# VectorE's first product of a two-product kernel: mask sums and finals in another order, block form from the fourth pair of output tiles on

## The chip, the cores and the metric

The kernel runs on the 8 cores of one Trainium2 chip, every core with the same program on its own 1024 of the 8192 tokens. No data goes between cores. The metric is device time in microseconds of the slowest core, the median of several runs. Engines are named as in the profile: PE (TensorE), DVE (VectorE), ACT (ScalarE), POOL (GpSimd, which only issues loads here) and SP (which issues stores).

## The reference, cut to what matters

```
x   = data                                          # 8192 x 4096
m   = block_sum_32x32(mask) > 0                     # one bit for each 32x32 block of the weight
x1  = x + layernorm(x) @ (weight * m).T             # the first product, masked
out = x1 + layernorm(x1) @ W_base.T + b_base        # the second product
         + 2 * sum over the top 2 experts e of p_e * (layernorm(x1) @ A_e.T) @ B_e.T
```

Everything is laid with features on the partitions, so an output tile is 128 features by 1024 tokens. Both layernorms are folded in behind the product: a column of ones in the moving operand gives the column sums of the weight (`colsum`, `cs1`, `cs2`), and `nbc` (minus the mean) and `rbc` (one over the deviation) are applied on the way out.

## The kernel before

A weight tile n is the 128 output features `tile_of(n)`, 4096 inputs wide, so it has 32 k tiles (kt) of 128. Tiles 2p and 2p+1 are a pair p: output features of the upper and of the lower half. Per tile POOL loads the mask (1 MB as bf16, from int32) into one of two slots `MK`, and the weights into one of four slots `W`, all through one queue, in the order of `prog_pool` (L298).

**Mask.** DVE sums the mask of a tile in five halving steps (`reduce_mask`, L463 to L472), PE sums across partitions with a small matmul (`block_sums`, L863 to L874, semaphore sRed from DVE, sBd back), DVE compares with zero (`compare`) and multiplies the weight tile in place (`mask_weights` or `multiply`, sMk). A mask slot is loaded again when its sum is done, a weight slot when its last matmul is.

**Plain tiles.** Tiles 0 to 7 (`NW` = 8, `PW` = 4) are multiplied plainly: 32 kt x 3 matmuls of 344 columns (`mm3`, L857; the loop L936). DVE takes a tile out of PSUM into `tt_`, a part of `fb` (`evict1_psum`, L532, sEv), multiplies by `rbc` and adds x (`evict1_sum`, L537 and L538), which makes the tile of X1 (sX1). The block sum of tile n + 1 stands within tile n, at kt 22 or 25, at kt 8 in tile 7, and that of tile 9 at kt 28 of tile 7.

**Block pairs.** Pairs 4 to 15 (L981 to L1064) use a 2x2 block form on the inputs kt = k0 to 15 and their partners kt + 16, with k0 = `k_first(p)` = max(6, p - 2). It needs seven block products instead of eight for them; the inputs below k0 are multiplied plainly. It needs sums of blocks of the weight (`masked_sums`, L613, sMs, and `masked_sum4`, L626, sM4) and four sums of blocks of x, made once (`x_sums` 1 to 4, L636, sTx; each is one step of 4096 and one of 1024 elements). They lie in rows of X1 that are written only later. With `duo_mm` a step of 516 columns goes as two matmuls of 258 into two banks (L969, L970), with `duo_data` as two of 256 (L974, L975), with `one_mm` as one of 512 (L979). In PE's order a pair is: part of product 2 (16 steps; mA12), product 1 (16 - k0 steps into banks 0 and 1, which must be free: mAf; mP1), the rest of product 2 (mP2), u2 on the masked sums (needs sMs, mP1c, and in pair 4 sTx 8; mU2), product 5 (mP5), `block_sums(2p + 2)`, the rest of c22 (2 k0 steps; mD), two sets of statistics (`stat_x1`), u3 (mU3), product 3 with `block_sums(2p + 3)` after its 16th step (mP3), and c21 (mP4). ACT copies the running sums of banks 0, 1 and 4 to `fb` in between (L398 to L406: mP1c, mU2c, mP5c, mU3c) and makes the squares of X1 tiles.

**DVE in a block pair** (L672 to L715), one step after another: reduce mask 2p + 2; `masked_sum4`; c11 (L681, L683, L654, L655); compare and multiply tile 2p + 2; reduce mask 2p + 3; two adds to c22 (L692, L695); compare and multiply tile 2p + 3; masked sums of pair p + 1; c12 (L702, L704 and its final); wait for mP4; L708 and L710, the first step of the finals of c21 and c22, which free banks 0 and 1 (mAf); the finals (`x1_part`, L654 and L655, a multiply and an add for each quarter). A helper `own` puts a semaphore and a wait behind a step whose result the next one reads.

DVE, ACT and PE each work strictly through their own list; only semaphores tie them. Behind pair 15 come the LoRA product (L1071) and the second product in block form on all inputs (L1087), which the change does not touch.

## Time and profile before

| | before |
|---|---|
| median of 3 runs | 952.55 us (951.05 to 953.67) |
| the profiled execution | 951.23 us, span of its slowest core 949.7 us |
| spans of the 8 cores | 946.7 to 949.7 us |
| mean granted clock of TensorE, by core | 0.993 to 0.996 of full |
| busy: PE / DVE / ACT / POOL | 889.5 / 652.5 / 141.0 / 83.9 us |
| first product, pairs 4 to 15 | 189.3 to 522.0 us |

A row of the trace gives the start and the length of an instruction on one engine, in us from the start of the span; in square brackets stands the idle time ahead of it and what ended it. Matmuls overlap: the spacing of their starts, not their length, says what one costs. The same holds for DVE, where a step can start a little before the one ahead of it ends.

### The profile page before, as it was taken

The numbers are of one execution on the slowest core, as the hardware profiler recorded it, in microseconds if no ns is written. First come the engines' busy times: TensorE is split into PE (matmuls) and PEld (weight loads), VectorE is DVE, ScalarE is ACT, GpSimd is POOL, SyncE is SP. The second block draws the span as 40 slices with busy tenths as digits, with TensorE's granted clock in tenths as the row PEclk, the third lists the DMA queues.
The fourth block names the chain that finished last, engine by engine and source line by source line (L and its number), as shares of the span: only waits on it lengthen the run. The fifth ranks groups of instructions, "written<-read, shape, count | busy, mean of one in ns | idle before, by whom it ended". The sixth has DMA issues, their size and how long they took to land.

```text
span 949.7 us, 16817 instructions; the slowest of 8 cores (946.7 to 949.7 us)
## 1 busy us (share of the span) xinstructions
PE 889.5 (94%) x6656; PEld 628.9 (66%) x6714; DVE 652.5 (69%) x879; ACT 141.0 (15%) x192; POOL 83.9 (9%) x123
## 2 busy tenths in 40 slices
PE   0659899999999999999999999999999999999998
PEld 0225566667676666676666777777777777777776
DVE  4013688899888888888873999665565666655665
ACT  0643000011111111111111220111110000101110
POOL 5200111000110111001000000000000000000000
PEclk9989999999999999999999999999999999999999
DMA  9999999999999999999943617666777766666641
GB/s 136 166 165 160 167 172 173 163 171 169 151 145 153 154 156 155 165 152 163 142 90 63 108 18 156 124 130 135 136 137 137 137 123 119 121 121 120 125 120 48
DMA packets 43117, 129.31 MB, mean 136 GB/s; under 512 B 2976, under 2 KB 7584, under 8 KB 43040
## 3 DMA queue, kind: packets, MB, share of 16 engines
q0 software_dynamic: 31344, 111.16, 73.5%
q1 hardware_dynamic: 11696, 17.08, 5.3%
q8 instruction: 54, 0.88, 0.4%
q14 instruction: 23, 0.19, 0.1%
HBM read 222.60 MB, written 16.78 MB: 252 GB/s over the span
## 4 chain that ended last, share of the span: by engine, by line
PE 72%; DVE 11%; DMA 6%; issue 5%; another core or an unknown queue 4%; DVEq 0%; POOL 0%; POOLq 0%
PE pbanks L979 21%; PE pbanks L970 14%; PE pbanks L969 14%; PE pbanks L974 8%; PE pbanks L975 7%; PE pbanks L859 7%; DMA W<-w_in 6%; DVE MK L466 2%; DVE fb L654 1%; DVE W L608 1%; DVE MK L467 1%; PE pbanks L879 1%; DVE W L497 1%; DVE MK L468 1%
## 5 line engine op out<-in xcount | busy, mean ns | idle before, releaser
L969 PE MATMUL pbanks<-X,W 128*128 128x258 bf16 x1096 | 245.0, 271 | 4.1 <-DVE fb L710 3.4
L970 PE MATMUL pbanks<-X,W 128*128 128x258 bf16 x1096 | 245.1, 274 | 0.0
L979 PE MATMUL pbanks<-X,W 128*128 128x512 bf16 x720 | 164.0, 379 | 1.5
L859 PE MATMUL pbanks<-X,W 128*128 128x344 bf16 x864 | 135.4, 315 | 20.2 <-DMA X<-xt_in 17.4
L974 PE MATMUL pbanks<-X,W 128*128 128x256 bf16 x632 | 141.1, 273 | 0.0
L975 PE MATMUL pbanks<-X,W 128*128 128x256 bf16 x632 | 141.0, 273 | 0.0
L859 PEld LDWEIGHTS pbanks<-X,W 128*128 128x128 bf16 x864 | 83.6, 99 | 68.1 <-issue 27.5
L979 PEld LDWEIGHTS pbanks<-X,W 128*128 128x128 bf16 x748 | 72.1, 98 | 78.8
L969 PEld LDWEIGHTS pbanks<-X,W 128*128 128x128 bf16 x1096 | 107.4, 98 | 20.2 <-issue 5.4
L970 PEld LDWEIGHTS pbanks<-X,W 128*128 128x128 bf16 x1096 | 104.9, 96 | 16.0
L466 DVE TENSOR_TENSOR MK<-MK 128x2048 bf16<-128x2048 bf16 x32 | 39.1, 1220 | 58.0 <-DMA MK<-mk_in 58.0
L974 PEld LDWEIGHTS pbanks<-X,W 128*128 128x128 bf16 x632 | 61.8, 98 | 16.7 <-issue 5.1
L388 ACT ACTIVATE fb<-X 128x1024 bf16<-128x1024 bf16 x32 | 33.7, 1054 | 245.6 <-DVE X L655 162.4
L975 PEld LDWEIGHTS pbanks<-X,W 128*128 128x128 bf16 x632 | 61.9, 98 | 11.6
L587 DVE TENSOR_TENSOR MK<-W 128x2048 bf16<-128x2048 bf16 x16 | 19.6, 1225 | 69.2 <-DMA W<-w_in 69.2
L970 PE MATMUL pbanks<-X,MK 128*128 128x258 bf16 x256 | 57.7, 274 | 0.0
L969 PE MATMUL pbanks<-X,MK 128*128 128x258 bf16 x256 | 57.7, 272 | 0.0
L356 POOL DMA_DIRECT2D W<-w_in x32 | 22.8, 714 | 384.8 <-PE pbanks L979 294.0
L979 PE MATMUL pbanks<-X,MK 128*128 128x512 bf16 x240 | 54.4, 379 | 0.9
L608 DVE TENSOR_TENSOR W<-W,mb 128x4096 bf16<-128x4096 bf16 x22 | 50.4, 2293 | 3.8 <-DVE mb L602 3.8
L302 POOL DMA_DIRECT2D MK<-mk_in x32 | 23.0, 719 | 319.5 <-DVE ms L472 316.0
L787 DVE TENSOR_TENSOR fb<-fb,pbanks 128x516 f32<-128x516 f32 x16 | 11.1, 692 | 50.7 <-PE pbanks L975 50.7
(199 smaller groups left out, 1032.6 us busy)
## 6 DMA issues: line engine op xcount, KB each, us to landing
W<-w_in POOLq DMA_DIRECT2D x32, 1056.0 KB, 13.0
MK<-mk_in POOLq DMA_DIRECT2D x32, 1024.0 KB, 12.4
W<-w_in POOLq DMA_DIRECT2D x30, 1024.0 KB, 16.9
yt_out<-fb SPq DMA_DIRECT2D x40, 256.0 KB, 8.4
X<-xt_in POOLq DMA_DIRECT2D x16, 512.0 KB, 37.6
yt_out<-XE SPq DMA_DIRECT2D x23, 256.0 KB, 11.7
W<-w_in POOLq DMA_DIRECT2D x8, 256.0 KB, 51.5
W<-a_in POOLq DMA_DIRECT2D x1, 1024.0 KB, 8.9
```

The lines of the kernel that those rows point to most:

```text
L302: g.dma_start(MK[:, n % 2, :], mk_in[tile_of(n)], max_dma_last_dim=8192).then_inc(sM[n % 2], 16)
L356: g.dma_start(W[:, i % NWB, :], w2_in[j // 2 + HT * (j % 2)], max_dma_last_dim=8448).then_inc(sW[i % NWB], 16)
L388: a.activation(sq[:, n % 2, :], X1[:, tile_of(n), 0:T], AF.Square).then_inc(sQ1, 1)
L466: own(v.tensor_tensor(m[:, 0:2048], m[:, 0:2048], m[:, 2048:4096], op=ALU.add))
L587: own(v.tensor_tensor(S1, a21, a22, op=ALU.add))
L608: v.tensor_tensor(w4, w4, mb[:, n % 2, :].rearrange("p (k j) -> p k j", j=4).unsqueeze(2) .broadcast_to([128, NT, 32, 4]), op=ALU.mult).th ...
L859: ins = t.matmul(piece(slot, c), lhs(i, kt), src[:, kt, PC * c:PC * (c + 1)], start=start, stop=stop, skip_group_check=True)
L969: t.matmul(bank(acc[0])[:, 0:EC], lw, row[:, 0:EC], start=start, stop=stop, skip_group_check=True)
L970: return t.matmul(bank(acc[1])[:, 0:EC], lw, row[:, TH // 2:TH // 2 + EC], start=start, stop=stop, skip_group_check=True)
L974: t.matmul(bank(acc[0])[:, 0:TH // 2], lw, row[:, 0:TH // 2], start=start, stop=stop, skip_group_check=True)
L975: return t.matmul(bank(acc[1])[:, 0:TH // 2], lw, row[:, TH // 2:TH], start=start, stop=stop, skip_group_check=True)
L979: return t.matmul(bank(acc), lw, row, start=start, stop=stop, skip_group_check=True)
```

## The change

`PW` goes from 4 to 3 (`NW` from 8 to 6), so pair 3 is in block form too, and every place that hangs on it moves: `x_sums(2)` goes from the loop's second round to its last one (n = 5), `x_sums(3)` and `x_sums(4)` go behind the masked sums of pair 3 and the finals of tile 5. PE's waits for the x sums are split (4 ahead of u2, 6 ahead of u3, 8 ahead of c21).

On DVE the pair's steps are laid side by side. `fold_mask` does one halving step of a mask; between its steps stand steps of the finals. All finals of c21, c22 and c12 of pair p - 1 go to the head of round p, behind mP4. The second compare and multiply follow the first one directly, and the adds of c22 come behind them, among the masked sums. `mark` and `need` take the place of `own`: the wait stands where the result is read. ACT makes the squares of two tiles one place later, and its copy of product 1 waits for mQf, a new semaphore (c12's column sums used). The last plain tile's eviction goes to `uu_` instead of `tt_`.

```diff
-PW = 4
+PW = 3
@@ prog_scalar
             for p in range(PW, HT):
                 m = p - PW + 1
-                squares(2 * p - 2)
                 a.wait_ge(mP1, m)
                 if p == PW:
-                    a.wait_ge(sX1, NW)
+                    a.wait_ge(sX1, NW - 1)
+                else:
+                    a.wait_ge(mQf, m - 1)
                 a.activation(halves(m11), duo(0, 1), AF.Copy).then_inc(mP1c, 1)
                 a.wait_ge(mU2, m)
                 a.wait_ge(sX1, 2 * p)
                 a.activation(halves(mu2), duo(0, 1), AF.Copy).then_inc(mU2c, 1)
-                squares(2 * p - 1)
+                squares(2 * p - 2)
                 a.wait_ge(mP5, m)
                 a.activation(m12, bank(4), AF.Copy).then_inc(mP5c, 1)
+                squares(2 * p - 1)
@@ prog_vector, evict1_psum and evict1_sum
+                to = uu_ if n == NW - 1 else tt_
@@ the plain rounds
-                if n < 7:
-                    x_sums(n - 2)
+                if n == 3:
+                    x_sums(1)
+                if n == NW - 1:
+                    x_sums(2)
+            evict1_psum(NW - 1)
             mask_weights(NW + 1)
-            evict1_psum(NW - 1)
             masked_sums(PW)
             evict1_sum(NW - 1)
+            x_sums(3)
+            x_sums(4)
@@ the block rounds, new
+            for p in range(PW, HT + 1):
+                m, q = p - PW + 1, p - 1
+                tail, body, ahead = p > PW, p < HT, p < HT - 1
+                if tail:
+                    v.wait_ge(mP4, m - 1)
+                    v.scalar_tensor_tensor(m22, nbc[:, H2], cs2, m22, op0=ALU.mult, op1=ALU.add)
+                    v.wait_ge(mCf, m - 1)
+                    v.scalar_tensor_tensor(halves(m21), ...).then_inc(mAf, 1)
+                    v.scalar_tensor_tensor(m12, nbc[:, H2], cs1, m12, op0=ALU.mult, op1=ALU.add).then_inc(mQf, 1)
+                if ahead:
+                    f = fold_mask(2 * p + 2, 2048)
+                if tail:
+                    v.wait_ge(mAf, m - 1)
+                    r21 = times_rbc(m21, H1, same)
+                    r22 = times_rbc(m22, H2, same)
...
+                if ahead:
+                    compare(2 * p + 2)
...
+                    multiply(2 * p + 2)
+                    compare(2 * p + 3)
+                    multiply(2 * p + 3)
@@ prog_tensor
-                    if n >= 2 and kt == (25 if n == 2 else 22 if n < 7 else 8):
+                    if n >= 2 and kt == (25 if n == 2 else 22 if n < NW - 1 else 8):
                         block_sums(n + 1)
-                    if n == NW - 1 and kt == 28:
+                    if n == NW - 1 and kt == 30:
                         block_sums(NW + 1)
@@ the block pairs
                 if p == PW:
-                    t.wait_ge(sTx, 8)
+                    t.wait_ge(sTx, 4)
...
+                if p == PW:
+                    t.wait_ge(sTx, 6)
...
+                if p == PW:
+                    t.wait_ge(sTx, 8)
```

The order on DVE behind the last plain tile's multiply, before (this is tile 9; L622 to L624 are the masked sums of pair 4, L537 and L538 the finals of tile 7, L466 to L472 the reduction of mask 10):

```order
L622 TENSOR_TENSOR SB<-W 128x1280 [waits weight_tile_masked]
L623 TENSOR_TENSOR SB<-SB,W 128x1280 [waits vector_own_chain]
L624 TENSOR_TENSOR W<-W 128x1280
L537 TENSOR_TENSOR fb<-fb,rbc 128x1024 [waits first_product_psum_free]
L538 TENSOR_TENSOR X_44<-fb,X 128x1024 [waits vector_own_chain]
L466 TENSOR_TENSOR MK<-MK 128x2048 [waits mask_slot0_landed]
L467 TENSOR_TENSOR MK<-MK 128x1024 [waits vector_own_chain]
L468 TENSOR_TENSOR MK<-MK 128x512 [waits vector_own_chain]
L469 TENSOR_TENSOR MK<-MK 128x256 [waits vector_own_chain]
L472 TENSOR_TENSOR ms<-MK 128x128 [waits vector_own_chain,mask_blocks_summed]
```

and after (L643 to L645 are the masked sums of pair 3, L561 and L562 the finals of tile 5, L668 and L671 the third and fourth sum of x, L483 and L481 the folds of mask 8):

```order
L562 TENSOR_TENSOR X_44<-fb,X 128x1024 [waits vector_own_chain]
L668 TENSOR_TENSOR X_44<-X 128x8x512
L668 TENSOR_TENSOR XE<-X 128x2x512
L671 TENSOR_TENSOR X_44<-X,X_44 128x8x512 [waits x_block_sums_ready]
L671 TENSOR_TENSOR XE<-X,XE 128x2x512 [waits x_block_sums_ready]
L483 TENSOR_TENSOR MK<-MK 128x2048 [waits mask_slot0_landed]
L483 TENSOR_TENSOR MK<-MK 128x1024 [waits vector_own_chain]
L483 TENSOR_TENSOR MK<-MK 128x512 [waits vector_own_chain]
L652 TENSOR_TENSOR W<-W,SB 128x1280 [waits masked_a12_read,masked_weight_sums_ready]
L483 TENSOR_TENSOR MK<-MK 128x256 [waits vector_own_chain]
L740 TENSOR_TENSOR fb<-fb,pbanks 128x516 [waits masked_product2_done,masked_product1_copied]
L481 TENSOR_TENSOR ms<-MK 128x128 [waits vector_own_chain,mask_blocks_summed]
```

The third and fourth sum of x stand between the last finals and the mask sum now, and steps of the first block round stand between the folds.

The order on PE in the first block round, before (pair 4; L979 on SB and XE is product 5, L873 the block sum of mask 10, L979 on W the rest of c22, L879 the statistics):

```order
L979 MATMUL pbanks<-X_44,SB 128x512 x8
L979 MATMUL pbanks<-XE,SB 128x512 x2
L873 MATMUL pbanks<-ms,bdb 128x128 [waits mask_tile_summed,weight_tile_masked]
L979 MATMUL pbanks<-X,W 128x512 x12
L879 MATMUL pbanks<-X_44,wrs 32x512 [waits x1_squares_ready]
```

and after (pair 3; L1054 is the single matmul, L948 the block sum, here of mask 8, L954 the statistics):

```order
L1054 MATMUL pbanks<-X_44,SB 128x512 x8
L1054 MATMUL pbanks<-XE,SB 128x512 x2
L948 MATMUL pbanks<-ms,bdb 128x128 [waits mask_tile_summed,weight_tile_masked]
L1054 MATMUL pbanks<-X,W 128x512 x12
L954 MATMUL pbanks<-X_44,wrs 32x512 [waits x1_squares_ready]
```

The place within the pair is the same; the pair is another, and with it the mask that must have been summed.

The order on DVE at the end of a pair and the head of the next, before (pair 4 to pair 5; L708 and L710 free banks 0 and 1):

```order
L704 SCALAR_TENSOR_TENSOR fb<-nbc,fb 128x512 [waits masked_c12_bank_free]
L654 TENSOR_TENSOR fb<-fb,rbc 128x512 [waits vector_own_chain]
L655 TENSOR_TENSOR X_44<-fb,X 128x512 [waits vector_own_chain]
L708 SCALAR_TENSOR_TENSOR fb<-nbc,pbanks 128x512 [waits masked_c21_done]
L710 SCALAR_TENSOR_TENSOR fb<-nbc,pbanks,fb 128x512
L654 TENSOR_TENSOR fb<-fb,rbc 128x512 [waits masked_c21_banks_free]
L655 TENSOR_TENSOR X_44<-fb,X 128x512 [waits vector_own_chain]
L654 TENSOR_TENSOR fb<-fb,rbc 128x512
L655 TENSOR_TENSOR X_44<-fb,X 128x512 [waits vector_own_chain]
L466 TENSOR_TENSOR MK<-MK 128x2048 [waits mask_slot0_landed]
L467 TENSOR_TENSOR MK<-MK 128x1024 [waits vector_own_chain]
L468 TENSOR_TENSOR MK<-MK 128x512 [waits vector_own_chain]
```

and after (pair 3 to pair 4; L706, L708 and L710 are the same steps and c12's, L675 and L678 the multiply and the add of the finals):

```order
L706 SCALAR_TENSOR_TENSOR fb<-nbc,pbanks,fb 128x512 [waits masked_c21_done]
L708 SCALAR_TENSOR_TENSOR fb<-nbc,pbanks 128x512 [waits masked_c12_bank_free]
L710 SCALAR_TENSOR_TENSOR fb<-nbc,fb 128x512
L483 TENSOR_TENSOR MK<-MK 128x2048 [waits mask_slot0_landed]
L675 TENSOR_TENSOR fb<-fb,rbc 128x512 [waits masked_c21_banks_free]
L675 TENSOR_TENSOR fb<-fb,rbc 128x512
L675 TENSOR_TENSOR fb<-fb,rbc 128x512 [waits masked_column_sums_of_upper_tile_used]
L483 TENSOR_TENSOR MK<-MK 128x1024 [waits vector_own_chain]
L678 TENSOR_TENSOR X_44<-fb,X 128x512 [waits vector_own_chain] x3
L483 TENSOR_TENSOR MK<-MK 128x512 [waits vector_own_chain]
L652 TENSOR_TENSOR W<-W,SB 128x1280 [waits masked_a12_read,masked_weight_sums_ready]
L483 TENSOR_TENSOR MK<-MK 128x256 [waits vector_own_chain]
```

The finals of c12 stood ahead of the wait for c21 and stand behind it now, and the folds of the mask stand among the finals instead of behind them.

## Rows read from the trace of the kernel before

**Rows 1.** The page: head, and section 1 (busy time, share of the span, instructions).
```profile
span 949.7 us, 16817 instructions; the slowest of 8 cores (946.7 to 949.7 us)
...
PE 889.5 (94%) x6656; PEld 628.9 (66%) x6714; DVE 652.5 (69%) x879; ACT 141.0 (15%) x192; POOL 83.9 (9%) x123
```

**Rows 2.** The waits of PE, whole span (us in total, times, longest us).
```profile
PE pbanks L969 <- DVE fb L710: 3.4, 4, 0.9
```

**Rows 3.** PE in order of time (start us, us, engine line op names shapes, count).
```profile
139.88 13.29 PE L859 MATMUL pbanks<-X,W 128*128 128x344 bf16 x90
...
187.94 0.22 PE L873 MATMUL pbanks<-ms,bdb 128*128 128x128 bf16 x1 [1.80 <-DVE ms L472]
...
189.30 0.27 PE L969 MATMUL pbanks<-X,W 128*128 128x258 bf16 x1
...
249.64 0.27 PE L969 MATMUL pbanks<-X,W 128*128 128x258 bf16 x1 [0.90 <-DVE fb L710]
...
249.87 0.27 PE L969 MATMUL pbanks<-X,W 128*128 128x258 bf16 x1
...
344.98 3.40 PE L979 MATMUL pbanks<-X,W 128*128 128x512 bf16 x15
...
521.96 0.74 PE L859 MATMUL pbanks<-X,W 128*128 128x344 bf16 x4
```

**Rows 4.** ACT in order of time: the copy of the second u2 sum (L401) of three pairs.
```profile
283.39 0.60 ACT L401 ACTIVATE fb<-pbanks 128x516 f32<-128x516 f32 x1 [3.00 <-PE pbanks L970]
...
311.06 0.60 ACT L401 ACTIVATE fb<-pbanks 128x516 f32<-128x516 f32 x1 [3.00 <-PE pbanks L970]
...
337.44 0.60 ACT L401 ACTIVATE fb<-pbanks 128x516 f32<-128x516 f32 x1 [3.00 <-PE pbanks L970]
```

**Rows 5.** DVE in order of time, plain tiles and the last of them.
```profile
146.72 2.28 DVE L644 TENSOR_TENSOR X<-X,X 128x4096 bf16<-128x4096 bf16 x1
...
149.53 1.28 DVE L532 SCALAR_TENSOR_TENSOR fb<-nbc,pbanks 128x1032 f32<-128x1032 f32 x1
...
150.92 1.23 DVE L537 TENSOR_TENSOR fb<-fb,rbc 128x1024 f32<-128x1024 f32 x1
...
154.93 0.29 DVE L494 TENSOR_SCALAR mb<-pbanks 128x128 bf16<-128x128 f32 x1 [1.46 <-PE pbanks L873]
...
157.60 1.22 DVE L466 TENSOR_TENSOR MK<-MK 128x2048 bf16<-128x2048 bf16 x1
...
160.86 2.28 DVE L647 TENSOR_TENSOR X<-X 128x4096 bf16<-128x4096 bf16 x1
...
187.36 0.23 DVE L472 TENSOR_TENSOR ms<-MK 128x128 bf16<-128x128 bf16 x1 [0.17 <-DVE MK L469]
```

**Rows 6.** DVE in order of time, the end of the first block pair.
```profile
212.43 2.29 DVE L608 TENSOR_TENSOR W<-W,mb 128x4096 bf16<-128x4096 bf16 x1 [0.17 <-DVE mb L602]
...
214.97 0.83 DVE L622 TENSOR_TENSOR SB<-W 128x1280 bf16<-128x1280 bf16 x1 [0.24 <-DVE W L608]
...
217.38 0.68 DVE L702 TENSOR_TENSOR fb<-fb,pbanks 128x512 f32<-128x512 f32 x1
...
219.01 0.69 DVE L654 TENSOR_TENSOR fb<-fb,rbc 128x512 f32<-128x512 f32 x1
...
219.81 0.69 DVE L655 TENSOR_TENSOR X<-fb,X 128x512 bf16<-128x512 f32 x1
...
220.42 0.75 DVE L708 SCALAR_TENSOR_TENSOR fb<-nbc,pbanks 128x512 f32<-128x512 f32 x1
```

**Rows 7.** The load of tile 7's mask alone: its issue and its time to landing.
```profile
L302 POOL DMA_DIRECT2D MK<-mk_in x1: 716/716/716, 134.9 to 134.9; - x1
...
DMA to landing us min/median/max: 20.3/20.3/20.3
```

**Rows 8.** The load of tile 7's weights, issued 0.7 us behind it: time to landing.
```profile
DMA to landing us min/median/max: 26.2/26.2/26.2
```

**Rows 9.** One stretch: us, busy PE, PEld, DVE, ACT, POOL; PEclk, DMA share, GB/s.
```profile
66.00:72.00 6.00, 5.34 (x21) 2.16 (x23) 0.62 (x3) 4.00 (x4) 1.43 (x2) 0.50 1.04 154
```

116 lines of the change are left out of this document (81 added, 35 removed).

## The prediction

> **What bounds the kernel now.** I read the page first, then the waits of PE, then PE and DVE in order of time. PE is busy 94% of the span and DVE 69% [rows 1], so a gain has to come out of work or idle time of PE. The page's mean hides a stage, though. In the block stage of the first product PE waits four times for the release of banks 0 and 1 (L710), 3.4 us in all [rows 2]. The mark L401 of pairs 7 and 8 stands 27.67 us apart, but that of pairs 8 and 9 only 26.38 us [rows 4]. PE's own work for a pair with k0 = 6 comes out of two spacings: a 512-wide matmul takes 0.216 us ((3.40 - 0.38) / 14) and a 258-wide one 0.11, so two of them 0.222 [rows 3]. Such a pair has 44 single 512s, 74 twins (twins of 256 counted like those of 258), about 0.6 us of statistics and block sums: 9.5 + 16.4 + 0.6 = 26.54 us. From mark to mark, pair 8 to 9 holds 117 of these instead of 118, which gives 26.3 against 26.38 seen. So pairs 4 to 8 pay 1.1 us each to DVE, which never rests there; later pairs are bound by PE within some tenths.
>
> **The marks.** Pair 4 starts at 189.30 [rows 3]. Pair 9 starts 41 twins (9.1 us) and a hand-over ahead of its L401 at 337.44 [rows 4], at 328.2. The LoRA product starts at 521.96 [rows 3]. Behind that the code is the same. So there are three stretches to cost: up to the start of pair 4, pairs 4 to 8 (138.9 us now), pairs 9 to 15 (193.8 us now).
>
> **Pair 3 in block form, PE's side.** Tile 6 and 7 as plain tiles cost 2 x 96 x 0.146 (13.29 us for 90 [rows 3]) = 28.0 us plus 0.6; as a block pair 26.54. That is 2 us of work saved. It also needs tile 7's weights, the four block sums of x and the masked sums about 9 us earlier.
>
> **Pair 3, DVE's side.** Here I lay the new order against the clock of the trace. The second block sum of x (2.81 us, from 146.72 to 149.53 [rows 5]) is moved back, so DVE would start on mask 7 at 157.60 - 2.81 - 1.46 (its wait for a block sum just before) = 153.3, but that mask lands only at 134.9 + 20.3 = 155.2 [rows 7]. The reduction takes 3.26 us (157.60 to 160.86 [rows 5]): 158.5. PE reaches the block sum, at kt 30 of tile 5, at 143.8 + 93 x 0.146 + 0.6 = 158.0 (143.8 is the end of tile 4, 27 matmuls behind 139.88 [rows 3]). A block sum starts 0.35 us behind its DVE row (187.59 to 187.94 [rows 3, 5]), so tile 5 ends, and pair 3 starts, at 159.2. From there:
> DVE: block sum 2 of x, 2.8 (161.3); eviction of tile 5, 1.28 (162.6); compare and multiply of tile 7, about half a us and 2.54 (212.43 to 214.97 [rows 6]; 165.6; the weights land at 135.6 + 26.2 = 161.8 [rows 8], so they are no bound); masked sums, 2.41 (168.0 [rows 6]); finals of tile 5, 2.5 (170.5); block sums 3 and 4 of x, 5.6 (176.1); mask 8 folded to 128 among masked_sum4 and the first add, 3.3 + 0.8 + 0.6 less what overlaps, 4.2 (180.3).
> PE: product 1, 2.2 (161.4); wait for the eviction until 162.8, **1.35**; 22 twins (167.7); wait for the masked sums until 168.1, **0.4**; u2 and product 5, 4.4 (172.5); and now the block sum of mask 8, which stands right behind product 5 in PE's order and can't start before 180.6: **8.1 us idle**. Everything of PE is queued behind it: the rest of c22, the statistics, u3, product 3 and 4. In the kernel before, the four x sums lay under plain tiles, and the first block sum that stands in the middle of a block pair was ready before PE came to it.
>
> **The clock.** Before 66.3 us PE had stood idle for 6.7 us, and in the 6 us behind that its granted clock was 0.50, the lower level of 1.2 GHz [rows 9]. An idle time of 8 us should bring the same. Half of 6 us, 3.0, is the upper bound of the loss, nothing the lower; I take 2.5, since in that row PE wasn't busy all the time. The Trainium skill, TensorE: Matmul & The Clock Gate, section on the HAM clock gate, says that the array runs at 1.2 GHz after idleness and gets 2.4 GHz only by activity; the row agrees.
> Sum: pair 4 starts at 159.2 + 26.54 + 1.35 + 0.4 + 8.1 + 2.5 = 198.1, that is **8.8 us later** than now.
>
> **Pairs 4 to 8.** Now DVE's steps lie beside steps that they don't depend on. A step that needs the one before it starts 0.80 us after it where its time is 0.69 (219.01 to 219.81), one that doesn't 0.61 (219.81 to 220.42) [rows 6]: 0.19 us less, for some 20 steps a pair. Does PE run freely then? All finals of a pair go behind its last product. Counted from the end of that: DVE gets there 0.9 us late at most (from PE's second block sum it needs 0.4 for the hand-over, 2.7 for compare and multiply and 4.0 for six sums of 0.61 to 0.74, 7.1 us, and PE has 6 singles and 22 twins left, 6.2 us). Banks 0 and 1 come free 1.5 us later, at 2.4, and PE wants them after 16 twins, 3.55: the 0.9 us wait at 249.64 [rows 3] goes. Next the mask must be summed: nine 512-wide f32 steps, 3 x 0.75 + 6 x 0.69; the folds, 2.84; masked_sum4 0.82; the add 0.68; less 14 overlaps of 0.08: 9.6 us. With 0.9 and 0.35 that is 10.85, and PE wants it at 42 x 0.222 + 10 x 0.216 = 11.5. Margin 0.65 us; no other wait is late. So 5 x 26.54 = 132.7 us, **6.2 us less**. The loads hold: a pair needs four, and masks and weights of tile 7 landed 6.6 us apart [rows 7, 8], so 26.4 at that pace; this is close, but DVE wants masks only 2 us into a pair and weights 14 us into it, and the stall of pair 3 has let them run ahead. The weights of tile 10 and 11, issued only when products 3 and 4 of pair 3 are done, come ahead of their multiply (tile 10's near 207, an estimate at that pace, against 213).
> The Trainium skill, VectorE: DVE Perf Modes, section on the DRAIN you can't avoid, says that a chain of Vector operations takes the same with and without semaphores. By that the weaving would give back nothing, and the sum would keep all 8.8 us; rows 6 speak against it, so it is a rival below.
>
> **Pairs 9 to 15.** PE's own work grows by 0.216 us a step of k0: 191.7 us. But the time ahead of the block sum shrinks with k0 (at k0 = 12, pair 14, to 36 x 0.222 + 4 x 0.216 = 8.9 us), while DVE needs 0.27 + 9.6 - 0.4 + 0.35 = 9.8: a new wait of 0.9 there, 0.6 at pair 13, 0.2 at pair 12. 193.4 against 193.8: **0.4 us less**.
>
> **The rest.** The last plain tile's finals in the other half of fb let ACT copy product 1 before they are done; that is no term by itself, since the wait for the masked sums ends later. The squares on ACT move behind the u2 copy; their statistics are wanted 4 us later, so this costs nothing. In pair 15 the finals of three quarters end some 0.1 us later than now, under the LoRA product.
>
> **Sum.** 8.8 - 6.2 - 0.4 = +2.2 us on the profiled execution's 951.23: 953.4. That execution lies 1.3 us below the median of the runs (952.55), so the forecast for the median is **954.7 us**. All times below are such medians.
>
> **Rivals.** (1) *The clock doesn't fall*, or is back at once: 2.5 us less, 952.2. For it: the idle time comes at another phase than that at 60 us, and work starts at full density behind it. 0.13. (2) *No long wait in pair 3*: mask 8 would have to be summed by 172.5. It lands about 6 us behind tile 7's weights, near 168 (an estimate at the pace of rows 7 and 8), so the data allows it, but DVE's queue is in order and 7.8 us of its work stand ahead. 952.55 - 8.4 = 944. This is how it ends clearly faster; also if half the steps of DVE there were cheaper than the rows. 0.12. (3) *DVE stays the bound in the block stage*: the second multiply of each pair now stands behind PE's second block sum with 7.1 us of chain behind it, and the mask sum behind nine finals. From 0.65 us more per pair than I count, PE waits at the block sum of every pair; if a step costs the same whatever stands between, the pair stays at the 27.67 us of rows 4 and the later ones as they are, and the time is 952.55 + 8.8 = 961.3. That is what the Trainium skill's rule on semaphores, named above, would do here. For it: about 30 more wait instructions between short steps. Against it: the spacings of rows 6. It costs 3 to 9 us more than now. 0.18.
>
> **How the numbers follow.** Forecast case 0.57, rivals 0.13, 0.12, 0.18. A difference within 0.3% (2.9 us) can't be told from none. The forecast's +2.2 has an error of some 1.5 us (clock, reach of the first waits), so I put 0.12 of its 0.57 beyond +2.9. Slower: 0.12 + 0.18 = 0.30; same: 0.45 + 0.13 = 0.58; faster 0.12. The range goes from 949.5 (rival 1 with every wait at its lower end) to 960.0, which takes in about half of rival 3 and leaves out rival 2.
>
> **What would show it.** A wait of PE for the row that sums mask 8 (L481), about 8 us long, near 173 us, with a clock of 0.50 behind it; the start of pair 4 near 198; L969's wait for the finals gone and L401's successor 26.5 us apart in pairs 4 to 8; small waits for L481 in pairs 12 to 14. A period of 27 us or more would make me wrong on the weaving, a wait of under 4 us near 173 wrong on DVE's order.

## The result and the profile after

| | before | after |
|---|---|---|
| median of 16 runs each | 952.66 us | 954.08 us |
| ratio, with its 95% interval | | 1.0019 (1.0010 to 1.0028) |
| the profiled execution | 951.23 us | 954.04 us |
| spans of the 8 cores | 946.7 to 949.7 us | 948.6 to 952.5 us |
| mean granted clock of TensorE, by core | 0.993 to 0.996 | 0.986 to 0.991 |
| start of the LoRA product | 521.96 | 524.52 |

The change costs about 1.8 us of 952.5, a difference that is small but clear of none by the interval (1.0010 at the least), and within the 0.3% named in the prediction. In some executions the cores of one die run at a lower granted clock and take longer; the ratios and the means over cores leave these out, and where a profiled execution is of that kind the rows are of a core of the other die. Section 1 of the page of the kernel after stands beside [rows 1]:

```profile
PE 892.2 (94%) x6714; PEld 629.6 (66%) x6714; DVE 640.1 (67%) x893; ACT 141.9 (15%) x196; POOL 84.1 (9%) x123
```

It tells nearly nothing: PE busy 94% as before. The waits of PE in the kernel after (us in total, times, longest us), to be held against [rows 2], do:

```profile
PE pbanks L948 <- DVE ms L481: 8.1, 2, 7.6
```

The 3.4 us of waiting for the finals have no row any more. In their place stands one wait of 7.6 us for the block sum of a mask. PE in order of time shows where it lies (start us, us, line, names, shapes, count, idle time ahead):

```profile
159.47 0.27 PE L1044 MATMUL pbanks<-X,W 128*128 128x258 bf16 x1
...
162.87 0.27 PE L1044 MATMUL pbanks<-X,W 128*128 128x258 bf16 x1 [1.02 <-DVE fb L555]
...
168.35 0.27 PE L1044 MATMUL pbanks<-X,SB 128*128 128x258 bf16 x1 [0.44 <-DVE W L645]
...
180.46 0.27 PE L948 MATMUL pbanks<-ms,bdb 128*128 128x128 bf16 x1 [7.57 <-DVE ms L481]
180.51 5.21 PE L1054 MATMUL pbanks<-X,W 128*128 128x512 bf16 x12
185.66 0.39 PE L954 MATMUL pbanks<-X,wrs 128*32 128x512 bf16 x2
...
198.05 0.27 PE L1044 MATMUL pbanks<-X,W 128*128 128x258 bf16 x1
...
212.26 0.39 PE L954 MATMUL pbanks<-X,wrs 128*32 128x512 bf16 x2
...
524.52 1.04 PE L934 MATMUL pbanks<-X,W 128*128 128x344 bf16 x6
```

Pair 3 starts at 159.47 and pair 4 at 198.05. The block sum of mask 8 follows 7.57 us behind the last matmul of product 5. The 12 singles behind it take 185.66 - 180.51 = 5.15 us, where 12 x 0.216 = 2.6 is their price: PE works at half its rate. From the first statistics (185.66) to those of pair 4 (212.26) it is 26.60 us, a pair without a wait, so the loss is over at 185.66. What DVE did meanwhile, in order of time:

```profile
167.91 1.22 DVE L561 TENSOR_TENSOR fb<-fb,rbc 128x1024 f32<-128x1024 f32 x1
...
170.37 2.29 DVE L668 TENSOR_TENSOR X<-X 128x4096 bf16<-128x4096 bf16 x1
...
173.17 2.29 DVE L671 TENSOR_TENSOR X<-X,X 128x4096 bf16<-128x4096 bf16 x1
...
175.98 2.54 DVE L483 TENSOR_TENSOR MK<-MK 128x2048 bf16<-128x2048 bf16 x3
...
179.98 0.22 DVE L481 TENSOR_TENSOR ms<-MK 128x128 bf16<-128x128 bf16 x1
```

DVE never rests here. From 167.91 to 175.98 it works on the finals of tile 5 and the x sums 3 and 4, and only then begins to fold the mask that PE waits for. The clock over the same time (us, busy PE, PEld, DVE, ACT, POOL; PEclk, DMA share, GB/s):

```profile
174.00:175.00 1.00, 0.00 (x0) 0.00 (x0) 1.00 (x1) 0.53 (x1) 0.00 (x0) 1.00 1.13 160
175.00:176.00 1.00, 0.00 (x0) 0.00 (x0) 1.00 (x3) 0.00 (x0) 0.00 (x0) 0.62 0.83 139
176.00:180.00 4.00, 0.00 (x0) 0.00 (x0) 3.79 (x8) 0.00 (x0) 0.00 (x0) 0.50 1.02 160
180.00:185.00 5.00, 4.54 (x12) 1.75 (x13) 4.72 (x11) 0.00 (x0) 0.72 (x1) 0.50 0.67 120
185.00:186.00 1.00, 1.00 (x10) 0.12 (x8) 1.00 (x2) 0.00 (x0) 0.00 (x0) 0.76 1.34 213
186.00:190.00 4.00, 4.00 (x36) 2.75 (x29) 1.43 (x1) 0.60 (x1) 0.72 (x1) 1.00 1.02 165
```

The granted clock falls while PE stands idle, to the lower of its two levels (1.2 GHz), and stays there until about 185.5, five us into work again. Last, ACT's copy of product 1 (L400), the mark of a pair, for pairs 4, 5, 8, 9, 13, 14 and 15:

```profile
204.13 0.60 ACT L400 ACTIVATE fb<-pbanks 128x516 f32<-128x516 f32 x1 [14.88 <-PE pbanks L1045]
230.74 0.60 ACT L400 ACTIVATE fb<-pbanks 128x516 f32<-128x516 f32 x1 [14.88 <-PE pbanks L1045]
...
310.56 0.60 ACT L400 ACTIVATE fb<-pbanks 128x516 f32<-128x516 f32 x1 [14.88 <-PE pbanks L1045]
336.94 0.60 ACT L400 ACTIVATE fb<-pbanks 128x516 f32<-128x516 f32 x1 [14.65 <-PE pbanks L1045]
...
444.69 0.60 ACT L400 ACTIVATE fb<-pbanks 128x516 f32<-128x516 f32 x1 [15.53 <-PE pbanks L1045]
472.57 0.60 ACT L400 ACTIVATE fb<-pbanks 128x516 f32<-128x516 f32 x1 [15.75 <-PE pbanks L1045]
501.04 0.60 ACT L400 ACTIVATE fb<-pbanks 128x516 f32<-128x516 f32 x1 [15.97 <-PE pbanks L1045]
```

(310.56 - 204.13) / 4 = 26.61 us a pair, against 27.67 in [rows 4]. That is a gain of 1.06 us in each of the four pairs 5 to 8; pair 9's mark stands 26.38 us behind pair 8's in both kernels. Pair 4 gains 1.4 us, its waits as the first block pair (L532 and L398 in the kernel before, 0.8 and 0.6 us), which stand at pair 3 now. Pair 3 eats all of it.

### The profile page after: what moved, and what is told of

It is laid out like the page before. It is cut to its first block, busy times and chain, and to the rows that moved or that the text cites. A ratio compares the mean times of both kernels' runs of the same rounds, so it can differ in the third digit from the quotient of the medians.

```text
span 952.5 us, 16937 instructions; the slowest of 8 cores (948.6 to 952.5 us)
## 1 busy us (share of the span) xinstructions
PE 892.2 (94%) x6714; PEld 629.6 (66%) x6714; DVE 640.1 (67%) x893; ACT 141.9 (15%) x196; POOL 84.1 (9%) x123
## 4 chain that ended last, share of the span: by engine, by line
PE 80%; DMA 10%; another core or an unknown queue 4%; DVE 4%; issue 2%; DVEq 0%; POOL 0%; POOLq 0%
PE pbanks L1054 26%; PE pbanks L1045 17%; PE pbanks L1044 16%; PE pbanks L1049 9%; PE pbanks L1050 9%; DMA MK<-mk_in 8%; DMA W<-w_in 2%; PE pbanks L934 2%; PE pbanks L954 1%; DVE MK L488 1%; DVE W L519 0%; PE pbanks L1252 0%; DVE MK L483 0%; DVE MK L489 0%
## 5 line engine op out<-in xcount | busy, mean ns | idle before, releaser
L1044 PE MATMUL pbanks<-X,W 128*128 128x258 bf16 x1140 | 254.7, 271 | 1.0 <-DVE fb L555 1.0
L1045 PE MATMUL pbanks<-X,W 128*128 128x258 bf16 x1140 | 254.7, 273 | 0.0
L1054 PE MATMUL pbanks<-X,W 128*128 128x512 bf16 x782 | 178.9, 383 | 0.0
L1049 PE MATMUL pbanks<-X,W 128*128 128x256 bf16 x648 | 144.7, 273 | 0.2 <-issue 0.2
L1050 PE MATMUL pbanks<-X,W 128*128 128x256 bf16 x648 | 144.6, 273 | 0.0
L1054 PEld LDWEIGHTS pbanks<-X,W 128*128 128x128 bf16 x782 | 76.0, 99 | 84.2 <-issue 2.8
L934 PE MATMUL pbanks<-X,W 128*128 128x344 bf16 x672 | 107.2, 316 | 20.2 <-DMA X<-xt_in 18.1
L1049 PEld LDWEIGHTS pbanks<-X,W 128*128 128x128 bf16 x648 | 63.4, 98 | 17.9 <-issue 6.1
L483 DVE TENSOR_TENSOR MK<-MK 128x2048 bf16<-128x2048 bf16 (+1 forms) x96 | 62.7, 653 | 1.4
L1054 PE MATMUL pbanks<-X,MK 128*128 128x512 bf16 x256 | 57.8, 379 | 0.0
L357 POOL DMA_DIRECT2D W<-w_in x32 | 22.9, 717 | 385.1 <-PE pbanks L1054 294.4
L632 DVE TENSOR_TENSOR W<-W,mb 128x4096 bf16<-128x4096 bf16 x24 | 55.0, 2293 | 2.4 <-DVE mb L626 2.4
L488 DVE TENSOR_TENSOR MK<-MK 128x2048 bf16<-128x2048 bf16 x8 | 9.8, 1225 | 60.4 <-DMA MK<-mk_in 60.4
```

The costliest lines, as they stand in the source:

```text
L357: g.dma_start(W[:, i % NWB, :], w2_in[j // 2 + HT * (j % 2)], max_dma_last_dim=8448).then_inc(sW[i % NWB], 16)
L483: return mark(v.tensor_tensor(m[:, 0:wide], m[:, 0:wide], m[:, wide:2 * wide], op=ALU.add))
L488: own(v.tensor_tensor(m[:, 0:2048], m[:, 0:2048], m[:, 2048:4096], op=ALU.add))
L632: v.tensor_tensor(w4, w4, mb[:, n % 2, :].rearrange("p (k j) -> p k j", j=4).unsqueeze(2) .broadcast_to([128, NT, 32, 4]), op=ALU.mult).th ...
L934: ins = t.matmul(piece(slot, c), lhs(i, kt), src[:, kt, PC * c:PC * (c + 1)], start=start, stop=stop, skip_group_check=True)
L1044: t.matmul(bank(acc[0])[:, 0:EC], lw, row[:, 0:EC], start=start, stop=stop, skip_group_check=True)
```

## The experiments

The theory: the woven order on DVE gains 5 to 6 us in pairs 4 to 8, and the pair in block form loses 7 to 8 us, by DVE's order (mask 8 summed late) and the clock behind it. Its rivals: that the weaving doesn't bring the shorter pairs; that mask 8 lands too late for another order; that waits on DVE cost nothing. Ratios are to the kernel before on the same chip, with 95% intervals; edits are against the kernel after unless said otherwise, and cut to what matters.

The slowest core is picked out of eight that scatter by some us, so a second measure is of use: the mean of the eight cores' spans, less that of the kernel before on the same chip. It has a standard error of 0.1 to 0.3 us.

| | mean over cores, less that of before |
|---|---|
| kernel after (the two profiled executions) | +2.4 us |
| kernel after (experiment 10's chip) | +2.6 |
| 1, woven rounds, pair 3 plain | -4.8 |
| 2, block form from pair 3, old rounds | +6.2 |
| 3, mask 8 first | -2.1 |
| 4, PE kept busy | +0.3 |
| 5, mask 8 first, second x sum early | -2.0 |
| 6, old buffer | +0.7 |
| 7, three edits at the last plain tile | -4.1 |
| 8, waits behind each step | +17.9 |
| 9, folds further ahead | -6.1 |
| 10, experiments 7 and 9 together | -6.0 |

### 1. The woven rounds alone, four plain pairs

```diff
-PW = 3
+PW = 4
-                to = uu_ if n == NW - 1 else tt_
+                to = tt_
@@ plain rounds, as in the kernel before
+                if n < 7:
+                    x_sums(n - 2)
...
-            x_sums(3)
-            x_sums(4)
```

> The woven block rounds alone: pair 3 stays two plain tiles, the x sums, the last plain tile's buffer and the place of its block sums are those of the kernel before. Theory (weaving takes 6 us out of pairs 4 to 8, block form of pair 3 costs more than that): pairs 5 to 8 at 26.6 us instead of 27.67, pairs 12 to 14 with waits of 1.5 us in all; the first pair keeps its 1.4 us of waits; 5.3 us less than before, about 947.3, ratio 0.994 to before. Rival (what was won in pairs 4 to 8 came from DVE's rest during the 8 us wait, not from the order of its steps): pairs at 27 us or more, ratio 0.998 to 1.000.

Measured: 948.33 us, ratio 0.9955 (0.9939 to 0.9972). It has pairs of 26.6 us like the kernel after (marks 225.29, 251.90, 278.51 and 305.11), and PE's waits in it are small (us in total, times, longest us):

```profile
PE pbanks L1040 <- DVE fb L555: 0.8, 1, 0.8
PE pbanks L944 <- DVE ms L481: 0.7, 2, 0.6
PE pbanks L1040 <- ACT fb L400: 0.6, 1, 0.6
```

DVE's new rounds are a gain of 4.3 us by themselves, four times 1.06. From its second mark (225.29) to the LoRA product (519.24) it takes 293.95 us; the kernel after, from 230.74 to 524.52, takes 293.78. All that parts the two (0.0064 x 952.5 = 6.1 us by the ratios, 5.45 by these two marks) therefore lies ahead of pair 5's mark. What differs there is pair 3 in block form and three edits at the last plain tile; experiment 7 shows that these three give nothing where pair 3 is plain.

### 2. The other half alone: block form from pair 3 on, DVE's old rounds

```diff
@@ against the kernel before
-PW = 4
+PW = 3
+                if n == 3:
+                    x_sums(1)
+                if n == NW - 1:
+                    x_sums(2)
...
+            x_sums(3)
+            x_sums(4)
```

(with the buffer, the place of the squares and the split waits for the x sums as in the kernel after).

> Block form from pair 3 on, with DVE's steps in the order of the kernel before (the x sums, buffer and block sums' places as in the changed kernel). Theory: the long wait in pair 3 is there (about 7 us, since mask 8 is reduced in one go), a clock of 0.50 behind it, and the pairs stay at 27.67 us: 7 to 8.5 us more than before, about 960, ratio 1.008. Rival (the waits of pairs 4 to 8 were a queue from the plain tiles, which a wait in pair 3 clears): ratio 1.002 as in the changed kernel.

Measured: 957.84 us, ratio 1.0059 (1.0044 to 1.0074), somewhat less than expected. ACT's marks of pairs 4 and 5:

```profile
202.65 0.60 ACT L397 ACTIVATE fb<-pbanks 128x516 f32<-128x516 f32 x1 [15.91 <-PE pbanks L976]
230.32 0.60 ACT L397 ACTIVATE fb<-pbanks 128x516 f32<-128x516 f32 x1 [15.88 <-PE pbanks L976]
```

and of PE's waits those for the finals (us in total, times, longest us) and for mask 8:

```profile
PE pbanks L975 <- DVE fb L716: 4.5, 5, 0.9
...
178.86 0.26 PE L879 MATMUL pbanks<-ms,bdb 128*128 128x128 bf16 x1 [6.68 <-DVE ms L472]
```

A pair takes 27.67 us as in the kernel before, and PE waits for the finals at five pairs instead of four. The two halves are +5.6 and -4.3 us; their sum, +1.3, is near the +1.8 of both together. By the mean over cores it is +1.4 against +2.4 to +2.6, so together they cost about 1 us more. The rows fit that: the wait for mask 8 is 6.68 us here and 7.57 in the kernel after, where steps of the pair stand between its folds.

### 3. Mask 8 ahead of the finals and the x sums

```diff
             masked_sums(PW)
+            reduce_mask(NW + 2)
             evict1_sum(NW - 1)
             x_sums(3)
+            masked_sum4(PW)
             x_sums(4)
```

(and no folds of mask 8 in the round of pair 3).

> The changed kernel with mask 8 reduced directly behind the masked sums of pair 3, ahead of the finals of tile 5 and the x sums 3 and 4, and masked_sum4 between these two. Theory (only DVE's order makes the 8 us wait): the block sum of mask 8 doesn't wait; the statistics and u3 wait about 2 us for the finals and x sum 3, the block sum of mask 9 about 2 us; no drop of the clock; 6.5 us less than the changed kernel, about 947.6, ratio to before 0.995. Rival (the load of mask 8, or DVE's sum of work up to that point, sets it): the wait only moves, ratio 1.000 or more.

Measured: 950.18 us, ratio 0.9989 (0.9967 to 1.0011), so 2.9 us less than the kernel after, where 6.5 were expected. On core 5, DVE's first fold of mask 8, and PE's wait for the mask behind it (each in order of time):

```profile
166.69 1.22 DVE L488 TENSOR_TENSOR MK<-MK 128x2048 bf16<-128x2048 bf16 x1
...
184.81 0.22 PE L952 MATMUL pbanks<-ms,bdb 128*128 128x128 bf16 x1 [2.96 <-DVE ms L481]
```

and the stretch behind it (columns as above):

```profile
184.00:192.00 8.00, 7.18 (x45) 5.12 (x46) 7.66 (x9) 0.00 (x0) 1.43 (x2) 0.79 1.03 166
```

DVE takes up mask 8 at 166.69 without an idle moment, so it had landed by then, 9 us before DVE turns to it in the kernel after (175.98); and PE's wait for it is gone. So its place in DVE's queue was the cause, not its landing. In its stead PE waits 2.96 us for the next one, mask 9, and 1.03 us for ACT's squares, and the clock falls again behind the wait (a mean of 0.79 over 8 us). The new wait was expected at 2 us and without that clock: one wait that is removed uncovers the next, here with the clock's price on top.

### 4. The clock by itself

34 matmuls that nobody reads, into a free bank, ahead of the block sum of mask 8. They keep PE busy through the wait and change nothing else.

```diff
+                if p == PW:
+                    for _ in range(34):
+                        t.matmul(bank(5), bdb[:], X[:, 0, 0:512], start=True, stop=True, skip_group_check=True)
```

> The changed kernel with 34 matmuls of 512 columns that nobody reads, 7.3 us, into the free bank 5 ahead of the block sum of mask 8. Theory (the 8 us wait costs another 2.5 us by the clock): granted clock 1.00 throughout, PE's useful work behind the wait starts at the same moment and runs at full rate, 2.5 us less than the changed kernel, about 951.5, ratio to before 0.999. Rival (the clock's drop costs nothing, since DVE's next steps are late anyway): no difference to the changed kernel, ratio 1.002.

Measured on core 4: the clock stays whole, here and in the five us behind it,

```profile
172.00:181.00 9.00, 8.78 (x43) 3.83 (x42) 8.79 (x12) 2.24 (x3) 0.00 (x0) 1.00 0.98 163
```

and the interval from the mark of pair 3 to that of pair 4 is 39.65 to 39.67 us on seven cores (38.79 on core 6), 39.6 on the mean of eight. In the kernel after it is 42.13 on core 2 and 40.61 to 42.06 on the others, 41.6 on the mean. So the clock takes 2.5 us on core 2 and 2.1 us on the mean. The cores differ in when the clock comes back. All eight stand idle for 7.5 to 7.6 us and fall to 0.50 meanwhile; core 2 works again from 180.46 and has the whole clock at 185.5, core 4, whose interval is 40.61, works again from 178.10 and has it at 180.9, 2.8 us into its work. From the mark of pair 4 to that of pair 15 both kernels take 296.9 us, so nothing is given back there.

The time of the slowest core shows less of it: 954.40 us, ratio 1.0016 (1.0006 to 1.0027), which can't be told from the kernel after's 1.0019. The mark of pair 3 itself scatters by 3 us over the cores of one execution (159.07 to 162.00 in the kernel after), and the slowest core is picked out of that scatter. The mean over cores has the whole of it: +0.3 us against the kernel after's +2.4 and +2.6.

### 5. The same with the second x sum at its old place

```diff
@@ against experiment 3
-                if n == NW - 1:
+                if n == 4:
                     x_sums(2)
```

> The third experiment (pair 3 in block form, mask 8 reduced first), and x sum 2 back in the round before, where DVE has 2 us of rest ahead of mask 7. Theory (with DVE's order mended, what is left in pair 3 is the loads: mask 9 lands near 180 and its sum is wanted at 182): the wait for the eviction of tile 5 goes, the block sum of mask 7 waits 0.8 us longer, that of mask 9 still 2 to 3 us; 0 to 1.5 us less than the third experiment, 949, and still slower than pair 3 plain with the same rounds (948.0). Rival (DVE's amount of work is the bound up to there): 2 us less, 947.9.

Measured: 949.95 us, ratio 0.9978 (0.9968 to 0.9988). Core 4, waits of PE from 140 to 330 us (us in total, times, longest us):

```profile
PE pbanks L952 <- DVE ms L481: 3.0, 1, 3.0
...
PE pbanks L952 <- DVE ms L494: 0.9, 1, 0.9
```

The wait for the eviction is gone, the one for mask 9 stays. With DVE's order mended as far as these two edits go, the pair in block form is still no better than the plain one (0.9955 in experiment 1). The two intervals overlap by a little (0.9968 to 0.9972); the mean over cores parts them, -2.0 us here and -4.1 in experiment 7, which has the pair plain and ran on the same chip. By that measure the early x sum gives nothing beyond experiment 3 either.

### 6. The last plain tile's buffer

```diff
@@ against the kernel after
-                    a.wait_ge(sX1, NW - 1)
+                    a.wait_ge(sX1, NW)
-                to = uu_ if n == NW - 1 else tt_
+                to = tt_
```

> The changed kernel with the last plain tile's finals back in their old buffer (ACT's copy of product 1 of the first pair waits for them). Theory: u2 of pair 3 starts 2 to 3 us later, at 171 instead of 168.3, but all of that comes off the wait for mask 8's block sum: no difference to the changed kernel, ratio 1.002 to before, and the wait for L481 5 us instead of 7.6. Rival: the delay adds up, 2.5 us more, ratio 1.0045.

Measured: 953.18 us, ratio 1.0008 (0.9999 to 1.0018). On core 4, PE in order of time:

```profile
167.79 0.27 PE L1044 MATMUL pbanks<-X,SB 128*128 128x258 bf16 x1 [3.48 <-ACT fb L400]
...
176.84 0.22 PE L948 MATMUL pbanks<-ms,bdb 128*128 128x128 bf16 x1 [2.86 <-DVE ms L481]
```

and two stretches:

```profile
165.00:173.00 8.00, 5.21 (x27) 3.39 (x28) 7.90 (x7) 1.81 (x3) 0.00 (x0) 0.79 1.04 170
173.00:180.00 7.00, 4.14 (x26) 1.54 (x24) 6.79 (x12) 1.88 (x3) 0.72 (x1) 1.00 1.04 160
```

u2 waits for ACT's copy, which now waits for the finals of tile 5, 3.5 us; and the wait for mask 8 is 2.9 instead of 7.6 us. DVE sets the end of the second one in both kernels, so a delay ahead of it costs nothing. The two waits are 6.3 us together where they were 8.0 (0.44 and 7.57): what is missing went into PE's work between them, part of which runs at the lower clock (0.79 is the mean of 8 us).

So the new buffer gains nothing in this kernel: it moves PE ahead to stand still later. It costs something, by the clock. With the old one the clock falls ahead of the wait for mask 8, where PE would have stood anyway; with the new one it is low when PE's work begins behind that wait. From the block sum of mask 8 to the mark of pair 4 it takes 21.2 us on five cores here and 22.5 to 22.9 on three, 21.8 on the mean; in the kernel after 22.6 to 23.7, 23.2 on the mean. That is 1.5 us, and the means over cores, +0.7 against +2.4 and +2.6, say the same. The ratios of the slowest core (1.0008 and 1.0019) have intervals that overlap, and alone would not show it.

### 7. The same edits with four plain pairs

```diff
@@ against experiment 1
-                    a.wait_ge(sX1, NW)
+                    a.wait_ge(sX1, NW - 1)
-                to = tt_
+                to = uu_ if n == NW - 1 else tt_
-            mask_weights(NW + 1)
             evict1_psum(NW - 1)
+            mask_weights(NW + 1)
-                    if n == NW - 1 and kt == 28:
+                    if n == NW - 1 and kt == 30:
```

> The first experiment (woven rounds, pair 3 plain) with the other three edits at the last plain tile: its eviction goes to the other half of fb, stands ahead of the last mask's multiply, and the block sum of mask 9 stands at kt 30. Theory: the waits of PE at the first block pair (0.8 us for the eviction, 0.6 us for the copy of product 1) go, and the one for the block sum of mask 9 is 0.9 us shorter; 2 us less than the first experiment, about 946. Rival (they are hidden by the masked sums, as the prediction had it for the changed kernel): no difference, 948.

Measured: 948.29 us, ratio 0.9961 (0.9948 to 0.9975), the same as experiment 1. The waits L555 and L400 of that one are gone, and PE waits further on (core 0: PE in order of time, and the stretch behind it):

```profile
203.71 0.22 PE L944 MATMUL pbanks<-ms,bdb 128*128 128x128 bf16 x1 [1.96 <-DVE ms L481]
...
204.00:212.00 8.00, 7.95 (x45) 3.93 (x45) 5.28 (x10) 0.60 (x1) 1.19 (x2) 0.79 1.03 171
```

The gain of 2 us was not there. The rival had the time right and the reason wrong: what hides the gain is not the masked sums of the pair but the sum of mask 10, which stands further on in DVE's queue. And the idle time, now in one piece, brings the clock down on three of the eight cores (0, 2 and 7): from the mark of pair 4 to that of pair 5 they take 34.1 us, the others 32.4.

### 8. Each wait right behind its step

```diff
@@ against experiment 1
             def mark(ins):
-                nonlocal dv
-                ins.then_inc(sDv, 1)
-                dv += 1
+                own(ins)
                 return dv
```

The order of the steps is that of experiment 1; only DVE waits for each marked step before it starts the next, whatever that one reads.

> The woven rounds with pair 3 plain (as the first experiment), but the wait for each of DVE's own steps stands right behind that step again; the order of the steps is unchanged. Theory (the gain is the hand-over of 0.19 us that another step hides, so the waits' places matter as much as the order): 7 hand-overs more ahead of each mask sum, so PE waits for it (L481) in every pair, about 1 us in pairs 5 to 8, growing to 2.3 us in pair 14; 8 to 10 us more than the first experiment, about 957. Rival (by the rule that a chain of Vector steps takes the same with and without semaphores): no difference to the first experiment, about 948.

Measured: 971.24 us, ratio 1.0197 (1.0182 to 1.0212), 23 us more than experiment 1, where 8 to 10 were expected. DVE on core 4 in order of time, within pair 7:

```profile
287.39 0.69 DVE L673 TENSOR_TENSOR fb<-fb,rbc 128x512 f32<-128x512 f32 x1 [0.17 <-DVE MK L481]
288.25 0.69 DVE L481 TENSOR_TENSOR MK<-MK 128x1024 bf16<-128x1024 bf16 x1 [0.17 <-DVE fb L673]
289.18 0.69 DVE L676 TENSOR_TENSOR X<-fb,X 128x512 bf16<-128x512 f32 x1 [0.24 <-DVE MK L481]
```

beside the same three steps of the kernel after, woven:

```profile
181.97 0.69 DVE L675 TENSOR_TENSOR fb<-fb,rbc 128x512 f32<-128x512 f32 x1
182.57 0.69 DVE L483 TENSOR_TENSOR MK<-MK 128x1024 bf16<-128x1024 bf16 x1
183.18 0.68 DVE L678 TENSOR_TENSOR X<-fb,X 128x512 bf16<-128x512 f32 x1
```

The spacings are 0.86 and 0.93 us against 0.60 and 0.61, for steps of the same length. PE then waits for the mask sums in nearly every pair (its waits on the slowest core),

```profile
PE pbanks L942 <- DVE ms L479: 17.4, 11, 2.5
```

and a pair takes 28.3 us (core 4, marks 250.11, 278.37 and 306.63), longer even than the 27.67 of the old order. So the place of DVE's waits is worth a lot here. The order of the steps does something of its own, too: PE's wait for banks 0 and 1, up to 0.9 us at each of four pairs in [rows 2], is left once (0.8 us, L702) on the slowest core. So the new order alone frees the banks in time, but with its waits behind each step it brings the mask sum too late and gains nothing. The Trainium skill, VectorE: DVE Perf Modes, section on the DRAIN you can't avoid, says that a chain of Vector operations takes the same with and without semaphores. These two kernels, 971.24 and 948.33 us, don't bear that out where each step waits for the one before it, and the measurement decides.

A rival lies in the kernel before: there the place of c12's multiply and add depends on the pair.

```
                if p < KM + KX:
                    x1_part(m12, 2 * p, H2, same).then_inc(sX1, 1)
                v.wait_ge(mP4, m)
...                                                 # L708 and L710, which free banks 0 and 1
                if p >= KM + KX:
                    x1_part(m12, 2 * p, H2, same).then_inc(sX1, 1)
```

KM + KX is 8, so from pair 8 on these two steps stand behind the ones that free the banks, as they do in the kernel after for all pairs (the description of the kernel before has the order of pairs 4 to 7); PE's four waits for L710 are those behind pairs 4 to 7. Could that move alone bring the shorter pairs? The trace of the kernel before speaks against it. From 224 to 335 us DVE waits for no other engine there, only for its own steps, so its list as a whole takes the 27.67 us, and a step that changes its place within the list doesn't shorten it. The move wins 1.3 us once (26.38 us from pair 8 to 9), and then the pairs are long again: 26.80 and 27.24 us, where the kernel after takes 26.60 and 26.82. In the kernel after DVE does have time to spare; from 204 to 335 us its waits (us in total, times, longest us) begin with

```profile
DVE mb L626 <- PE pbanks L948: 16.3, 5, 3.3
```

### 9. The mask's folds further ahead

In experiment 1, each fold stands behind one multiply or add of the finals instead of two or three, so that the mask is summed before the wait for product 2.

```diff
@@ against experiment 1
                     r21 = times_rbc(m21, H1, same)
+                if ahead:
+                    need(f)
+                    f = fold_mask(2 * p + 2, 1024)
+                if tail:
                     r22 = times_rbc(m22, H2, same)
+                if ahead:
+                    need(f)
+                    f = fold_mask(2 * p + 2, 512)
```

(and so on for the folds to 256 and 128).

> The first experiment (woven rounds, pair 3 plain) with the mask's five folds each behind one multiply or add of the finals, so that the mask sum ends 2.6 us earlier behind the end of a pair (7.0 instead of 9.6 us). Theory (in pairs 12 to 14 PE waits for the mask sum, since product 2, 1, u2 and 5 together get shorter with k0): the waits for L481 there go; the marks of pairs 12 to 15 stand 27.3 us or more apart as before only by PE's own work; 1.5 us less than the first experiment, about 946.5. Rival (these pairs are longer for another reason, as ACT's copies or the clock): no difference, 948.

Measured, on a chip where the kernel before took 955.50 us: 949.00 us, ratio 0.9937 (0.9923 to 0.9950). The marks of pairs 13 to 15:

```profile
440.92 0.60 ACT L400 ACTIVATE fb<-pbanks 128x516 f32<-128x516 f32 x1 [15.53 <-PE pbanks L1044]
468.39 0.60 ACT L400 ACTIVATE fb<-pbanks 128x516 f32<-128x516 f32 x1 [15.75 <-PE pbanks L1044]
496.08 0.60 ACT L400 ACTIVATE fb<-pbanks 128x516 f32<-128x516 f32 x1 [15.97 <-PE pbanks L1044]
```

27.47 and 27.69 us, against 27.88 and 28.47 in the kernel after: 1.2 us, and the row of PE waiting for L481 is gone. That was the last wait for DVE in pairs 9 to 15. The intervals of this run and of experiment 1 overlap, but the marks show the gain, and so does the mean over cores, -6.1 against -4.8 us. This version beats the kernel before and the kernel after.

### 10. Experiments 7 and 9 together, and the kernel after again

> The same with the three edits at the last plain tile as well. Theory (with them alone nothing was won, since PE then waited 2.0 us for the sum of mask 10, which ended behind masked_sum4 and the first add): the folds end 1.3 us earlier there too, so 1 us less than with the folds alone, about 945.5. Rival (mask 10 or 11 lands too late for more): no difference to the folds alone.

Measured: 950.11 us, ratio 0.9943 (0.9930 to 0.9957): nothing beyond experiment 9, as the rival had it. On the slowest core DVE stands idle for the load of mask 11:

```profile
210.06 1.23 DVE L483 TENSOR_TENSOR MK<-MK 128x2048 bf16<-128x2048 bf16 x1 [4.16 <-DMA MK<-mk_in]
```

and PE then waits 1.69 us for its sum; five of the eight cores wait 1.2 to 1.7 us there. So the loads are the next bound at this place.

> The changed kernel as it is, beside these two on one chip: 954 us, ratio to before 1.002. If the ratio is off by more than 0.001, the ratios of the other experiments must be read with that.

Measured: 957.83 us, ratio 1.0026 (1.0014 to 1.0038), on the same chip as these two. All kernels take some 3 us more on it; the order among them is that of the other chips.

## Why the prediction came out as it did, point by point

The forecast was 954.7 us, measured were 954.08; +2.2 us on the profiled execution, measured were +2.8 there and +1.8 by the ratio. By stretches, in the two profiled executions: 8.75 us later at the start of pair 4 (forecast 8.8), 5.7 us won in pairs 4 to 8 (forecast 6.2), 0.5 in pairs 9 to 15 (forecast 0.4). That the first is so near is in part luck, as the mark of pair 3 scatters by 3 us over the cores and the slowest one is compared.

- **DVE takes 1.1 us of each of pairs 4 to 8.** The new period is right: 26.61 us a pair where 26.54 was forecast, and 133.0 us for the five pairs (198.05 to 331.08), forecast 132.7. The old one was read 0.2 us too long: pair 9 of the kernel before starts at 328.03, not 328.2, so 138.7 us and not 138.9 were to be cut. And it isn't 1.1 us in each of five pairs, but 1.06 in pairs 5 to 8, and in pair 4 the waits of a first block pair. The cause was right: DVE never rested in those pairs, and does now. Experiments 1 and 2 show that DVE's new rounds bring the gain, since either set of rounds keeps its period with 3 and with 4 plain pairs, and experiment 8 shows that the new order brings none of it unless the waits stand at the reader. The old order with its waits at the reader was not run.
- **The start of pair 3.** 159.47, forecast 159.2. As forecast, the landing of mask 7 bounds it and not DVE's queue: DVE stands idle for 1.99 us ahead of that mask's first fold at 155.37, forecast 155.2.
- **The waits in pair 3.** 1.02 for the eviction (forecast 1.35), 0.44 for the masked sums (0.4), 7.57 for mask 8 (8.1). By the spacings of the matmuls' starts, which is how the forecast counts, they are 1.2, 0.6 and 7.7: the idle time in brackets begins at a modelled end, some 0.16 us later. The walk of DVE's queue held to 0.3 us at each step: mask 8 was forecast to be summed at 180.3, and its last fold ends at 180.20.
- **The clock.** 5.15 us for 12 singles of 2.6: 2.55 us lost, forecast 2.5. Experiment 4, which takes the fall away, gives 2.5 for this core and 2.1 for the mean of the cores. The step was right in place, in level and in size for this core; that some cores lose less was not foreseen.
- **Sum of pair 3.** Pair 4 starts at 198.05, forecast 198.1.
- **Pairs 9 to 15.** 193.4 us (331.08 to 524.52), forecast 193.4; the kernel before takes 193.9 for them (from 328.03). The extra waits at pairs 12, 13 and 14 are read off the marks: a pair grows by 0.216, so 27.25, 27.47 and 27.69 would be free of waits (experiment 9 has just these), and 27.30, 27.88 and 28.47 are there: 0.05, 0.4 and 0.8 us, forecast 0.2, 0.6 and 0.9, each too high by 0.1 to 0.2.
- **"No term by itself" for the buffer.** This step failed, though the sum doesn't show it, since the waits and the clock behind them were forecast for the kernel with the new buffer. The prediction said that the wait for the masked sums ends later than the one for ACT's copy. Experiment 6 shows the copy 3.5 us late without the new buffer, so u2 does start earlier by it; what eats that is the wait for mask 8 behind it, and the clock then costs about 1.5 us more than with the old buffer.
- **Rival 1, the clock stays:** it fell. **Rival 2, no long wait:** the wait came; experiment 3 shows that the data would have allowed otherwise, as the rival said, but its 8.4 us of gain were too large, since mask 9 bounds the pair next. **Rival 3, DVE stays the bound:** out by the period of 26.61 us. Experiment 8 shows a kernel in which DVE does bound the pairs, at 28.3 us each; the prediction put such a case at 27.67, so its price was too low.

The larger misses lie in the expectations of the experiments. Experiment 3 was expected to gain 6.5 us on the kernel after and gained 2.9 (some 4.5 by the mean over cores): the wait for mask 9 was 1 us longer than expected, and the fall of the clock behind it was not expected at all. Experiment 8 was expected to cost 8 to 10 us and cost 23. The likely reason, which no run shows apart, is that the delay was counted per step only, and not through the round from DVE's mask sum to PE's block sum and back to DVE's compare (in experiment 8 DVE itself waits 1.17 us for the block sum in pair 7). Experiment 7 was expected to gain 2 and gained nothing.

Open stays what the waits at the reader would bring in the old order, and how much of the clock's 2.1 us the slowest core of an execution keeps, since experiment 4's time doesn't part from the kernel after's.

## What to carry to other kernels

When a stage is brought forward, write down what stands ahead, in each in-order queue, of every result that the stage wants; here 8 us of work (finals and x sums) that PE wanted later stood ahead of a mask sum of 4 us that it wanted at once, and the idle time cost the clock as well. On a chain of short steps, put steps of an independent chain between, and the wait at the reader: both together brought 1.06 us a pair, and the same order with each wait right behind its step was a loss. Look at the mean over cores beside the slowest core: two effects of 1.5 and 2 us, which the marks show as well, are lost in the scatter of the slowest. Test the halves of a combined change apart: this one was a gain of 0.45% and a loss of 0.6% that looked like nothing.
